# Graph attention: the query and the exponentials that VectorE broadcasts are kept in PSUM instead of SBUF

## What was changed

The tile's query, until now the SBUF buffer `q_t`, becomes the first 128 columns of PSUM bank 7, which no other engine uses during the attention. The 64 exponentials per partition of a chunk, which ScalarE still writes to `expo` in SBUF, are copied by VectorE to the next 64 columns of that bank, in the order slot, head, followed by a drain; the weighing reads them there. The two large multiplications thus have one input in SBUF and one in PSUM, where before both were in SBUF. The copy of the query, once per tile, now writes PSUM.

```diff
-        q_t = sb("q_t", [P, HID])
...
         p_t2 = psum[7]
+        q_t = psum[7][:, 0:HID]
+        expo_p = psum[7][:, HID:HID + CH * HEADS].rearrange("p (s h) -> p s h", h=HEADS)
...
                 nc.vector.tensor_tensor(prod[:, :, :, 0:DH], kv[:, bass.ds(u, 1), :, 0:HID].rearrange("p u s (h d) -> p (u s) h d", d=DH),
-                                        q_t[:, :].rearrange("p (h d) -> p h d", d=DH).unsqueeze(1).to_broadcast((P, CH, HEADS, DH)), ALU.mult)
+                                        q_t.rearrange("p (h d) -> p h d", d=DH).unsqueeze(1).to_broadcast((P, CH, HEADS, DH)), ALU.mult)
...
                 wait_count(dve, S["e_done"], ql + 1)
+                nc.vector.tensor_copy(expo_p, expo[:, bass.ds(v, 1), :, 0:CH].rearrange("p a h s -> p (a s) h"))
+                dve.drain()
                 nc.vector.tensor_tensor(wv[:, bass.ds(v, 1), 0:CH, :].rearrange("p a s (h w) -> p (a s) h w", w=VW),
                                         kv[:, bass.ds(u, 1), :, HID:KV].rearrange("p u s (h w) -> p (u s) h w", w=VW),
-                                        expo[:, bass.ds(v, 1), :, 0:CH].rearrange("p a h s -> p (a s) h").unsqueeze(3).to_broadcast((P, CH, HEADS, VW)),
+                                        expo_p.unsqueeze(3).to_broadcast((P, CH, HEADS, VW)),
                                         ALU.mult).then_inc(TR[2], 1)
...
-                nc.vector.tensor_copy(q_t[:, :], q_all[:, bass.ds(t, 1), :])
+                nc.vector.tensor_copy(q_t, q_all[:, bass.ds(t, 1), :])
```

## The program it belongs to

```python
q = (h @ Wq.T + bq)[dst].reshape(-1, HEADS, D_HEAD)     # HEADS 8, D_HEAD 16
k = (h @ Wk.T + bk)[src].reshape(-1, HEADS, D_HEAD)
v = (h @ Wv.T + bv)[src].reshape(-1, HEADS, D_HEAD)
alpha = jnp.sum(q * k, axis=-1) / float(np.sqrt(D_HEAD))
amax = jax.ops.segment_max(alpha, dst, num_segments=n)
ex = jnp.exp(alpha - amax[dst])
denom = jax.ops.segment_sum(ex, dst, num_segments=n)
a = ex / (denom[dst] + 1e-16)
out = jax.ops.segment_sum((a[:, :, None] * v).reshape(-1, f), dst, num_segments=n)
```

## Baseline

| | us |
|---|---|
| time, median of 3 (lowest to highest) | 6602.03 (6600.8 to 6608.38) |
| the profiled execution's span | 6612.7 |
| GpSimd busy | 4044.3 (61%) |
| TensorE matmul busy | 3323.5 (50%) |
| VectorE busy | 2995.4 (45%) |
| ScalarE busy | 1213.2 (18%) |

### Its profile

The page is one execution under the profiler, slowest core; times in us unless marked ns, Lnnn a source line. Parts: engine busy times, 40 slices in busy tenths (PEclk is TensorE's granted clock), DMA queues, the critical chain, the costliest instruction groups (busy, mean ns, idle before and its releaser), DMA issues.

```text
span 6612.7 us, 86961 instructions
## 1 busy us (share of the span) xinstructions
PE 3323.5 (50%) x16088; PEld 2834.9 (43%) x16089; DVE 2995.4 (45%) x5251; ACT 1213.2 (18%) x2564; POOL 4044.3 (61%) x3778
## 2 busy tenths in 40 slices
PE   5018876733455556334555553445445534454555
PEld 5018876233344444333444433334444333344443
DVE  4414433044554552445545534455555244554553
ACT  0003200211122222111222221112222211122222
POOL 0300020177777774777777757777777477777773
PEclk9999988565666666666666665666667666666666
DMA  1002354043333332433333324333333243333331
GB/s 51 9 5 72 109 188 157 27 98 99 98 97 99 97 98 64 97 99 97 97 99 97 97 67 97 99 98 99 99 98 97 65 96 99 99 97 99 98 96 33
DMA packets 290834, 592.18 MB, mean 90 GB/s; under 512 B 150027, under 2 KB 152489, under 8 KB 282710
## 3 DMA queue, kind: packets, MB, share of 16 engines
q0 software_dynamic: 178608, 493.68, 29.0%
q1 hardware_dynamic: 112062, 97.08, 5.0%
HBM read 552.21 MB, written 39.48 MB: 89 GB/s over the span
## 4 chain that ended last, share of the span: by engine, by line
POOL 32%; issue 24%; DMA 19%; PE 13%; POOLq 4%; DVE 4%; SPq 2%; DVEq 1%; ACT 1%; ACTq 0%
POOL pool_a L513 16%; POOL pool_a L518 14%; DMA pool_a<-kvtab,ids 10%; DMA ids<-slot_ids 7%; PE psum L1313 4%; POOLq L298 3%; PE psum L1383 2%; PE psum L1382 2%; PE psum L1272 1%; DVE pool_a L638 1%; PE psum L1333 1%; POOLq L516 1%; DMA arena<-counts 1%; SPq L417 1%; PE psum L1412 1%
## 5 line engine op out<-in xcount | busy, mean ns | idle before, releaser
L1419 PE MATMUL psum<-wv,ident 128*128 x8352 | 1894.1, 416 | 2505.1 <-DVE wv L915 2502.7
L1419 PEld LDWEIGHTS psum<-wv,ident 128*128 128x128 f32 x8352 | 1779.3, 313 | 2669.3 <-issue 2669.1
L513 POOL DMA_INDIRECT pool_a<-kvtab,ids x1856 | 2011.1, 1084 | 604.4 <-issue 543.6
L518 POOL DMA_INDIRECT pool_a<-kvtab,ids x1664 | 1779.8, 1070 | 507.0 <-issue 501.8
L892 DVE TENSOR_TENSOR prod<-pool_a,q_t 128x1024 f32<-128x1024 f32 x464 | 568.9, 1226 | 1957.5 <-SPq L378 1872.3
L1166 ACT ACT_TABLE_LOAD x384 | 492.7, 1283 | 2385.7 <-DVE delta L902 2301.7
L910 DVE TENSOR_TENSOR wv<-pool_a,expo x464 | 599.5, 1292 | 194.6 <-issue 171.3
L898 DVE TENSOR_REDUCE score<-prod 128x1088 f32 x464 | 597.3, 1287 | 116.9 <-issue 116.9
L531 POOL DMA_INDIRECT xtab<-pool_b,posn x50 | 47.9, 959 | 636.4 <-DVEq L698 630.6
L531 POOL DMA_INDIRECT kvtab<-pool_b,posn x100 | 107.9, 1079 | 453.0 <-ACTq L1134 417.0
L1166 ACT ACTIVATE expo<-delta x464 | 121.9, 263 | 791.1 <-DVE delta L902 786.9
(11 more groups left out here) (205 smaller groups left out, 3133.5 us busy)
## 6 DMA issues: line engine op xcount, KB each, us to landing
pool_a<-kvtab,ids POOLq DMA_INDIRECT x3520
arena<-counts SPq DMA_DIRECT2D x60, 800.0 KB
counts<-pool_b SPq DMA_DIRECT2D x52, 400.0 KB
pool_a<-counts SPq DMA_DIRECT2D x15, 800.0 KB
ids<-slot_ids SPq DMA_DIRECT2D x464, 4.0 KB
pool_a<-xtab SPq DMA_DIRECT2D x3, 800.0 KB
slot_ids<-pool_b SPq DMA_DIRECT2D x116, 4.0 KB, 1.4
pool_a<-natural SPq DMA_DIRECT2D x1, 1600.0 KB, 6.3
```

Of the source, the lines that this page charges most:

```text
L513: pool.indirect_dma_start(rows[:, u, s, :], None, table, bass.IndirectOffsetOnAxis(ap=ids[:, u, s:s + 1], axis=0)).then_inc(rows_ld[u], 16)
L518: pool.indirect_dma_start(rows[:, u, s, :], None, table, bass.IndirectOffsetOnAxis(ap=ids[:, u, s:s + 1], axis=0)).then_inc(rows_ld[u], 16)
L1419: mm = nc.tensor.matmul(p_acc[:, 0:HEADS * VW], ident[:, :], wv[:, bass.ds(g % 2, 1), s, :], start=(s == 0), stop=(s == CH))
```

## Timing with the edit

New time over old: 0.941, so faster.

| | before | after |
|---|---|---|
| time, median of 4 (lowest to highest), us | 6603.86 (6600.8 to 6608.38) | 6213.43 (6207.87 to 6227.69) |
| ratio | | 0.941, 95% interval 0.9396 to 0.9423 |
| profiled execution's span, us | 6612.7 | 6214.5 |
| GpSimd busy, us | 4044.3 | 3616.3 |
| VectorE busy, us | 2995.4 | 3172.3 |

What follows compares the result with a forecast made beforehand. GpSimd's back-to-back gathers in attention were taken to bound the kernel: 6602 us less 387 of stalls plus 25 given back makes 6240 us, range 6190 to 6340.

Steps and rivals of the forecast that it cites:

- GpSimd's stream of gathers sets the pace in attention: Attention stage: 3520 row gathers issued back to back on GpSimd set the pace; a free one takes 0.95 us plus 0.30 gap.
- A gather is held to the end of a long VectorE operation with two SBUF inputs: Query product and weighing: gathers begun inside wait for their end, not so with one SBUF input; 447 us of stalls overall.
- The sum, 387 us off and 25 given back: Whole kernel: 6602 us less 387 of gather stalls, plus about 25 returned, gives 6240 us.
- The saving read off one chunk: Query product and weighing: stalls of 0.51 and 0.38 us in one chunk, times 464 chunks, would be 413 us.
- What is given back: Half chunks too short to cover the next ids' return, and layer ends showing VectorE's extra copies: about 25 us, an estimate.
- The rival on the slower side: Gathers held by any VectorE operation moving much data, whatever its inputs: nothing saved, 6632 us; chance of slower 0.03.
- The milder miss: PSUM reads are slower, or id loads become the limit: only half is saved, near 6400 us; no separate chance given.
- the 60 us kept back for other operations: Part of the 447 us of stalls expected to remain, for the gate's two-SBUF-input operations and chunks without these phases.

## Afterwards

### Why the prediction was right

The main cause of the measured outcome: before, gathers were held while VectorE ran the query product or the weighing, the two long operations that read both inputs from SBUF. With the broadcast input in PSUM they are no longer held. The gathers' busy time fell by 422 us, from 3790.9 to 3368.6, and the kernel's time by 390, from 6603.86 to 6213.43 us.

- **GpSimd's stream of gathers sets the pace in attention: right.** 422 us less of it gave 390 us less time. VectorE does not set it: with the new copy and its drain done twice per chunk, which put off VectorE's work by 161 us in all, the changed kernel took 6243.77 us, 18 to 30 us more.
- **A gather is held to the end of a long VectorE operation with two SBUF inputs: right, and shown.** With only the query in PSUM the kernel took 6391.03 us against 6610.22 for the kernel before beside it; of the gathers that began well inside an operation, none of 427 in the product was held and all 230 in the weighing were (one of them took 1.79 us in place of 0.95). With only the exponentials in PSUM it took 6430.43 us, and it was the other way round: all 427 in the product, none of 429 in the weighing. With both copied as in the change but kept in SBUF it took 6718.19 us, and all 422 and 447 were held. The last differs from the changed kernel only in where the inputs lie, so neither the order of the copy nor its timing brings the gain. The Trainium skill, SBUF — State Buffer, in "Who interferes with whom", says that a VectorE instruction with two SBUF inputs contends with a GpSimd instruction that reads SBUF, and one with at most one SBUF input, outside the two-port modes, does not. That the gathers read SBUF for their row ids is an inference; no run took that read away.
- **The sum, 387 us off and 25 given back: the saving was mis-sized a little, the cost less so.** The forecast took 3520 free gathers of 0.95 us, 3344 us, from the 3790.9 and left 60 of the 447 us of excess, for operations that keep two SBUF inputs and for chunks with other phases. After, 3368.6 - 3344 = 25 us were left, so the 387 us should have been 422. The saving read off one chunk, 413 us for 464 chunks, was close to the 419 us that the whole trace of before puts to the two operations. Of the gathers' excess left, the gate's product, 2.16 us long with two SBUF inputs, is the largest part. In 16 of the 20 groups of five tiles it holds one gather, as here after the change:

```profile
3130.69 2.16 DVE L984 TENSOR_TENSOR triw<-tri,wbeta_bc 128x1920 f32<-128x1920 f32 x1 [0.19 <-issue]
...
3131.52 2.15 POOL L514 DMA_INDIRECT pool_a<-kvtab,ids  x1 [0.30 <-issue]
3132.92 2.15 DVE L987 TENSOR_REDUCE gate<-triw 128x5 f32<-128x1920 f32 x1
3133.98 0.94 POOL L514 DMA_INDIRECT pool_a<-kvtab,ids  x1 [0.30 <-issue]
```

  Its neighbour L987, just as long with one input, leaves the next gather at 0.94 us.
- **What is given back: about right, 32 us against 25.** It is the 422 us less the 390 between the medians; by the spans of the two profiled executions, 398 us apart, it is 24. The idle time before the lower slots' gathers rose from 604.4 to 627.2 us. In part it is the half chunks, as forecast: the 48 gaps after a chunk of only four gathers, beyond the usual 0.30 us, went from 3.9 to 16.6 us in all. One of them after the change, where GpSimd waits for the next chunk's ids:

```profile
3199.94 0.94 POOL L514 DMA_INDIRECT pool_a<-kvtab,ids  x1 [0.30 <-issue]
...
3202.00 0.94 POOL L514 DMA_INDIRECT pool_a<-kvtab,ids  x1 [1.11 <-DMA ids<-slot_ids]
```

  Another 7 us lie some 90 us into each of the four layers, taken together, and the idle time before the stores of keys and values at the layers' ends rose by 15 us (453.0 to 467.7), while these stores themselves took 6 us less (107.9 to 102.2).
- **The rival on the slower side, gathers held by any VectorE operation that moves much: wrong.** The weighing is as long after as before (1287 against 1292 ns) and writes the same SBUF buffer, and of 465 gathers that began inside it none is held. The milder miss, slower reads from PSUM, did not come either.

The forecast of 6240 us lay 27 us above. The term that was off is the 60 us kept back for other operations.

### What to carry to other kernels

When GpSimd's indirect DMAs set the pace, look at the spread of one gather's duration, not at its mean: here, each gather that was held ended 0.81 to 0.84 us after the VectorE operation that held it. Moving the small broadcast input of a long two-input operation to PSUM frees the gathers and costs one small copy. Where an input can't move, the phase counts too: with the gather typically 0.3 us earlier in the same operation, the kernel took 108 us more over 464 chunks.

### What the runs showed of the hardware

- A gather was held only if it began more than about 0.03 to 0.05 us into the operation. One that began earlier held the operation instead, but far more briefly. In the kernel before, a gather that ran from 3046.95 to 3047.89 us overlapped the start of the two-input product at 3047.61, which took its usual 1.23 us. With the query alone in PSUM, 111 gathers began in the first 0.05 us of a weighing; they took their usual 0.95 us, and the weighing 1.33 to 1.37 us in place of 1.29. Another 25 that began in the same 0.05 us, and all 259 from there up to the weighing's last 0.18 us, were held to its end (the longest for 2.07 us); the 168 that began in the last 0.18 us were not. One of the 111:

```profile
1339.48 1.37 DVE L910 TENSOR_TENSOR wv<-pool_a,expo  x1 [0.34 <-issue]
1339.52 0.95 POOL L518 DMA_INDIRECT pool_a<-kvtab,ids  x1 [0.30 <-issue]
```

  The same section of the Trainium skill's SBUF — State Buffer says that whichever of the two starts first keeps the pair of ports for its whole instruction. The traces agree for a VectorE operation that comes first (the 259 above). A gather held a weighing for at most 0.08 us, and not for its whole 0.95; what it does in that time no run shows.
- Two SBUF inputs are not the only way to hold a gather. In the kernel before, L1014, a short operation (0.34 us) on one SBUF tensor with two values per partition, held 9 of the 20 gathers that began in it, each for about 0.1 us (they took 1.04 to 1.05 us); why these 9 and not the others, no run shows. Long operations with one input did not: 460 gathers began in the reduction L898, and none took over 0.96 us.
- A held gather's duration follows the operation's remainder: 1.29 - 0.79 + 0.83 = 1.33 us for a start 0.79 us into the weighing, 1.29 - 0.48 + 0.83 = 1.64 for 0.48.
- An inserted instruction of 0.22 us with its drain, all inputs in SBUF, made the kernel 108 us slower than before, although VectorE waited some 1840 us for rows in that run: an engine with time to spare can still set the other's stalls by when it starts.
